# Two rows of x scaled by two engines, values and a turned tile placed elsewhere, an output in two column halves, and a short operation ahead of the centring

**Profiler page.** One profiled execution on the slowest core, in us unless ns is written; L12 is line 12 of the kernel. 1 busy time (PEld: TensorE's weight loads), 2 busy tenths in 40 slices (PEclk: granted clock), 3 DMA queues, 4 the chain that ended last, 5 costly groups with the idle time before them and its releaser, 6 DMA issues.

```text
span 181.8 us, 3915 instructions; the slowest of 8 cores (180.1 to 181.8 us)
## 1 busy us (share of the span) xinstructions
PE 163.8 (90%) x1304; PEld 129.1 (71%) x1304; DVE 129.2 (71%) x473; ACT 103.8 (57%) x343; POOL 53.3 (29%) x57
## 2 busy tenths in 40 slices
PE   6697989999999989887979999997999999999960
PEld 6677988876488459646769888886987787556520
DVE  0667569968655996968784666674851789999963
ACT  2147722987762646896472653635342499999610
POOL 3200000583370269272630000000002085676202
PEclk9999999999999999999999999999999999999997
DMA  6999999999950187000617789685000000000011
GB/s 192 206 322 287 268 307 322 292 282 337 315 142 6 26 263 218 18 0 5 161 73 182 220 227 227 186 273 219 0 4 2 0 0 2 5 0 4 2 58 58
DMA packets 8903, 25.95 MB, mean 143 GB/s; under 512 B 1076, under 2 KB 2868, under 8 KB 8628
## 3 DMA queue, kind: packets, MB, share of 16 engines
q1 hardware_dynamic: 8884, 25.72, 47.8%
HBM read 25.06 MB, written 0.66 MB: 141 GB/s over the span
## 4 chain that ended last, share of the span: by engine, by line
PE 49%; DVE 15%; DMA 14%; ACT 8%; issue 7%; POOL 3%; SPq 2%; POOLq 1%; DVEq 0%; ACTq 0%
PE ps L1110 31%; DMA stage<-in_units 10%; PE ps L1220 6%; DMA cols<-in_cols 5%; ACT t L553 4%; DVE w_lo L290 3%; PE ps L1206 3%; DVE t L849 2%; PE ps L1274 2%; PE ps L1309 2%; PE ps L1188 2%; DVE ps L831 2%; PE ps L1244 2%; POOL t L345 2%; SPq L298 2%
## 5 line engine op out<-in xcount | busy, mean ns | idle before, releaser
L553 ACT ACTIVATE t<-t,neg_max 128x128 f32<-128x128 f32 x128 | 49.6, 390 | 7.9 <-DVE neg_max L849 7.7
L345 POOL TENSOR_TENSOR t<-t,recip 128x512 f32<-128x512 f32 x30 | 31.0, 1040 | 58.0 <-DVE recip L733 55.6
L286 ACT CAST w_hi<-stage 128x1024 fp32r<-128x1024 f32 x22 | 22.9, 1048 | 18.3 <-DMA stage<-in_units 18.2
L1110 PE MATMUL ps<-xT_hi,w_hi 128*128 128x256 f32 x96 | 26.6, 284 | 1.3 <-ACT kT_cross L541 1.3
L290 DVE TENSOR_TENSOR w_lo<-stage,w_hi 128x1024 fp32r<-128x1024 f32 x22 | 26.6, 1218 | 1.2 <-ACT w_hi L286 1.2
L1110 PE MATMUL ps<-xT_hi,w_lo 128*128 128x256 f32 x96 | 26.5, 284 | 0.4 <-DVE w_lo L290 0.3
L1110 PE MATMUL ps<-xT_lo,w_hi 128*128 128x256 f32 x96 | 26.3, 284 | 0.0
L459 POOL TENSOR_TENSOR X<-X,rows 128x512 f32<-128x512 f32 x8 | 11.0, 1385 | 47.8 <-PE ps L1095 45.9
L553 ACT ACTIVATION_READ_ACCUMULATOR t<-t,neg_max 128x1 f32 x128 | 24.1, 188 | 0.0
L1220 PE MATMUL ps<-ident,t 128*128 128x128 f32 x124 | 18.9, 279 | 2.0 <-ACT pT L331 1.1
L1220 PEld LDWEIGHTS ps<-ident,t 128*128 128x128 f32 x124 | 13.9, 141 | 8.7 <-issue 4.5
(11 more groups left out here) (109 smaller groups left out, 283.9 us busy)
## 6 DMA issues: line engine op xcount, KB each, us to landing
stage<-in_units SPq DMA_DIRECT2D x22, 512.0 KB, 6.3
w_plain<-in_units SPq DMA_DIRECT2D x11, 512.0 KB, 7.9
k_blocks<-in_units SPq DMA_DIRECT2D x4, 512.0 KB, 12.6
rows<-in_rows SPq DMA_DIRECT2D x1, 1280.0 KB, 18.2
rows<-in_rows SPq DMA_DIRECT2D x1, 1024.0 KB, 17.0
rows<-in_rows SPq DMA_DIRECT2D x1, 576.0 KB, 7.7
z<-in_x SPq DMA_DIRECT2D x1, 512.0 KB, 4.1
t<-in_ctx SPq DMA_DIRECT2D x1, 512.0 KB, 6.4
```

What stands on the lines that cost most here:

```text
L286: nc.scalar.copy(w_hi[:, n % RING, :], stage[:, n % STAGES, :]).then_inc(unit_high, 1)
L345: multiply(tn, tn, recip[:, at % T_RING, :].unsqueeze(2).to_broadcast([P, QUAD, P]), ALU.mult).then_inc(probs_done, 1)
L553: ins = nc.scalar.activation(tn, tn, ACT.Exp, bias=neg_max[:, at % T_RING, i:i + 1], scale=-1.0, accum_out=sums[:, at % T_RING, i:i + 1])
L1110: mm = nc.tensor.matmul(dst, stationary[s], moving[m], start=first and n == 0, stop=last and n == len(passes) - 1)
```

**Timings so far.**

- time, median of 2 runs: 184.94 us (184.64 to 185.23)
- the profiled execution: its time: 183.76 us
- its span, slowest core: 181.8 us (cores 180.1 to 181.8)
- granted clock of the cores: 0.985 to 0.997
- PE busy: 163.8 us, 90%
- DVE busy: 129.2 us, 71%
- ACT busy: 103.8 us, 57%
- POOL busy: 53.3 us, 29%
- chain of waits, by engine: PE 49%, DVE 15%, DMA 14%, ACT 8%, issue 7%, POOL 3%
- chain of waits, largest lines: PE L1110 31%, DMA stage<-in_units 10%, PE L1220 6%, DMA cols<-in_cols 5%

**Task.**

```python
def _L0_xattn_ref(hidden_states, encoder_states, ltor_mask, cross_mask, ...):
    ln_out = layernorm(hidden_states, ln1_s, ln1_b)
    q, k, v = jnp.split(ln_out @ w_qkv + b_qkv, 3, axis=-1)
    ctx = merge_heads(attention(split_heads(q), split_heads(k), split_heads(v), ltor_mask))   # 16 heads of 32
    x = hidden_states + ctx @ w_ao + b_ao
    ln_out = layernorm(x, ln2_s, ln2_b)
    q = ln_out @ w_q + b_q
    kv = encoder_states @ w_kv + b_kv
    ...
    x = x + merge_heads(attention(...)) @ w_co + b_co
    ln_out = layernorm(x, ln3_s, ln3_b)
    return x + gelu(ln_out @ w1 + b1) @ w2 + b2

def _L1_xattn_ref(hidden_state, encoder_hidden_state, mask, Wq, bq, Wk, bk, Wv, bv, Wo, bo, gamma, beta):
    q = hidden_state @ Wq + bq                  # 32 heads of 16, 8 heads of keys and values
    ...
    x = (softmax(q k / sqrt(HD) + mask) v) @ Wo + bo + hidden_state
    return (x - mean) * rsqrt(var + EPS) * gamma + beta
```

**Modification.**

- Start: of the two halves of x, DVE scales and shifts one and also rounds its high part; ACT scales and shifts the other and rounds it. The first weight piece is rounded after that.
- `scores` waits for the queries of one group of heads at a time.
- `values(GROUPED, 1)` is cut in two, one half on either side of `attend(CROSS, 0)`; DVE takes the second half's result after `row_max(CROSS, 5)`.
- The turn of cross tile 4 stands between the second and third quarter of the cross output of sequence 0. Its copy moves from ACT to DVE.
- The exponentials of the first grouped tile go by head.
- The last output is made in two column halves in two banks, each added and measured by itself.
- In the last two layer norms DVE does a reciprocal of one column before it centres the row.

```diff
--- before.py
+++ after.py
@@ -56,8 +56,9 @@
 PT_RING = 4
-KEPT_BY_DVE = (7, 8, 9, 15, *range(16, 30))
+KEPT_BY_DVE = (7, 8, 9, 12, 15, *range(16, 30))
 LAST_CROSS = TILES[CROSS] - 1
+BY_HEAD = (FIRST_TILE[CROSS] + TILES[CROSS] // B, FIRST_TILE[GROUPED])
 VALUE_WIDTH = {SELF: 32, CROSS: 32, GROUPED: 48}
@@ -163,6 +164,7 @@
         mean_var = sb("mean_var", [P, B, 4])
+        spacer = sb("spacer", [P, 1])
 
@@ -176,7 +178,7 @@
         x_loaded = [sem(f"x_loaded{b}") for b in range(B)]
-        rows_shifted = sem("rows_shifted")
+        rows_shifted, late_rows_shifted = sem("rows_shifted"), sem("late_rows_shifted")
         ctx_loaded = sem("ctx_loaded")
@@ -193,10 +195,11 @@
         early_normed, early_row_made = sem("early_normed"), sem("early_row_made")
+        left_made, left_added, left_stats = sem("left_made"), sem("left_added"), sem("left_stats")
         made = {kind: sem(f"{kind}_made") for kind in ("ctx", "row", "k", "q", "v", "out")}
...
         kept = {kind: sem(f"{kind}_kept") for kind in ("ctx", "row", "k", "q", "v", "out")}
-        row_high, o_kept = sem("row_high"), sem("o_kept")
+        first_row_high, row_high, o_kept = sem("first_row_high"), sem("row_high"), sem("o_kept")
         kept["o"] = o_kept
@@ -518,7 +521,7 @@
                 if ph == SELF:
-                    act.wait_ge(rows_shifted, b + 1)
+                    act.wait_ge(late_rows_shifted, 1)
                     source = x_plain[:, :, every_other(b)]
@@ -543,12 +546,13 @@
                 at = FIRST_TILE[ph] + n
-                by_head = (ph, n) == (CROSS, TILES[CROSS] // B)
+                by_head = at in BY_HEAD
                 if not by_head:
...
                     if by_head:
-                        act.wait_ge(*((head_max, i + 1) if i < QUAD - 1 else (max_done, at + 1)))
+                        heads = (QUAD - 1) * BY_HEAD.index(at) + i + 1
+                        act.wait_ge(*((head_max, heads) if i < QUAD - 1 else (max_done, at + 1)))
                     tn = t[:, at % T_RING, i, :]
@@ -567,13 +571,22 @@
 
+            def scale_and_shift_late():
+
+                job = ("row", SELF, 1)
+                act.wait_ge(made["row"], count(job))
+                for c in range(C):
+                    ins = nc.scalar.activation(x_plain[:, c, every_other(1)], bank(job)[:, c * P:(c + 1) * P],
+                                               ACT.Identity, bias=col("ln_b", SELF, c), scale=col("ln_s", SELF, c))
+                ins.then_inc(late_rows_shifted, 1)
+
             keep_ctx(0)
             keep_ctx(1)
-            high_of_rows(SELF, 0)
+            act.wait_ge(cols_loaded, 16)
+            scale_and_shift_late()
+            keep_keys(CROSS, 0)
+            high_of_rows(SELF, 1)
             round_unit(act, 0)
-            high_of_rows(SELF, 1)
-            act.wait_ge(cols_loaded, 16)
-            keep_keys(CROSS, 0)
             keep_keys(CROSS, 1)
@@ -616,7 +629,6 @@
             exponentials(CROSS, 7)
-            keep_turned(act, nc.scalar.copy, CROSS, 4)
             keep_turned(act, nc.scalar.copy, CROSS, 5)
@@ -691,10 +703,6 @@
 
-            def statistics(ph, b):
-                moments(ph, b)
-                center(ph, b)
-
             def normalise(ph, b):
@@ -721,7 +729,10 @@
                 job = ("row", ph, b)
-                dve.wait_ge(row_high, (B if ph == MLP else 0) + b + 1)
+                if (ph, b) == (SELF, 0):
+                    dve.wait_ge(first_row_high, 1)
+                else:
+                    dve.wait_ge(row_high, 1 if ph == SELF else 2 + b)
                 here = every_other(b) if ph == SELF else tokens(b)
@@ -761,6 +772,35 @@
                 nc.vector.tensor_copy(oT[:, B - 1, 2:4, :], chunks(ps[:, 1, 0:2 * P])).then_inc(late_o_kept, 1)
+
+            def let_root_begin(ph, b):
+
+                dve.wait_ge(eps_added, ln_at(ph, b) + 1)
+                nc.vector.reciprocal(spacer[:, :], minus_half[:, :])
+
+            def last_norm():
+
+                b, at, job = B - 1, ln_at(GROUPED, B - 1), ("out", GROUPED, B - 1)
+                dve.wait_ge(bias_added, at + 1)
+                for half in range(2):
+                    here = slice(half * D // 2, (half + 1) * D // 2)
+                    dve.wait_ge(*((made["out"], count(job)) if half else (left_made, 1)))
+                    nc.vector.tensor_tensor(z[:, b, here], (ps[:, 1, :] if half else bank(job))[:, 0:D // 2],
+                                            X[:, b, here], ALU.add).then_inc(kept["out"] if half else left_added, 1)
+                    dve.wait_ge(*((kept["out"], count(job)) if half else (left_added, 1)))
+                    nc.vector.bn_stats(stats[:, b, half, :],
+                                       z[:, b, here]).then_inc(stats_done if half else left_stats, 1)
+                dve.wait_ge(left_stats, 1)
+                dve.wait_ge(stats_done, at + 1)
+                dve.wait_ge(rstd_done, at - 1)
+                nc.vector.bn_aggr(mean_var[:, b, 0:2],
+                                  stats[:, b, :, :].rearrange("p h s -> p (h s)")).then_inc(aggr_done, 1)
+                dve.wait_ge(aggr_done, at + 1)
+                nc.vector.tensor_scalar(mean_var[:, b, 2:3], mean_var[:, b, 1:2], EPS[GROUPED], None,
+                                        ALU.add).then_inc(eps_added, 1)
+                let_root_begin(GROUPED, b)
+                center(GROUPED, b)
+                normalise(GROUPED, b)
 
@@ -782,6 +822,7 @@
                                         ALU.add).then_inc(eps_added, 1)
+                let_root_begin(MLP, b)
                 center(MLP, b)
@@ -793,7 +834,7 @@
 
-                dve.wait_ge(row_high, 2 * B + 1)
+                dve.wait_ge(row_high, 2 * B)
                 for half, source in enumerate((bank(("row", MLP, B - 1)), ps[:, 3, :])):
@@ -851,7 +892,7 @@
                         neg_max[:, at % T_RING, i:i + 1])
-                    if i < QUAD - 1 and (ph, n) == (CROSS, TILES[CROSS] // B):
+                    if i < QUAD - 1 and at in BY_HEAD:
                         ins.then_inc(head_max, 1)
@@ -872,7 +913,8 @@
             scale_and_shift(SELF, 0)
-            scale_and_shift(SELF, 1)
+            dve.wait_ge(rows_shifted, 1)
+            nc.vector.tensor_copy(xT[0][:, :, every_other(0)], x_plain[:, :, every_other(0)]).then_inc(first_row_high, 1)
             low_of_rows(SELF, 0)
@@ -958,14 +1000,15 @@
             mask_scores(CROSS, 5)
+            row_max(CROSS, 5)
             keep_values(GROUPED, 1)
-            row_max(CROSS, 5)
             mask_scores(CROSS, 6)
...
             row_max(CROSS, 7)
+            keep_turned(dve, nc.vector.tensor_copy, CROSS, 4)
             reciprocals(CROSS, 6)
@@ -1071,9 +1114,7 @@
             normalise(GROUPED, 0)
-            add_output(GROUPED, 1)
-            statistics(GROUPED, 1)
-            normalise(GROUPED, 1)
+            last_norm()
 
@@ -1132,7 +1173,11 @@
             def keys(ph, m):
-                pe.wait_ge(row_high if ph == SELF else kept["ctx"], B)
+                if ph == SELF:
+                    pe.wait_ge(first_row_high, 1)
+                    pe.wait_ge(row_high, 1)
+                else:
+                    pe.wait_ge(kept["ctx"], B)
                 project_columns(("k", ph, m), m, xT if ph == SELF else [cT], slice(0, TOK), made["k"])
@@ -1159,6 +1204,17 @@
 
+            def values_in_part(b, half):
+
+                job = ("v", GROUPED, b)
+                dst = bank(job) if half else claim(job)
+                weights = unit_there(pe, ("kv", GROUPED, 0))
+                for c in range(2 * half, 2 * half + 2):
+                    mm = multiply(dst[:, 0:P], [cT[:, c, tokens(b)]], [w[:, (C + c) * P:(C + c + 1) * P] for w in weights],
+                                  c == 0, c == C - 1)
+                if half:
+                    mm.then_inc(made["v"], 1)
+
             def project_output(ph, b):
@@ -1171,18 +1227,26 @@
                 pe.wait_ge(o_kept, outputs_kept(ph, b, c))
-                mm = multiply(bank(("out", ph, b)), [oT[:, b, c, :]], [w[:, (c % 2) * D:(c % 2 + 1) * D] for w in weights],
-                              c == 0, c == C - 1)
+                if (ph, b) == (GROUPED, B - 1):
+                    for half, dst in enumerate((bank(("out", ph, b)), ps[:, 1, :])):
+                        at = (c % 2) * D + half * D // 2
+                        mm = multiply(dst[:, 0:D // 2], [oT[:, b, c, :]], [w[:, at:at + D // 2] for w in weights],
+                                      c == 0, c == C - 1)
+                        if c == C - 1 and not half:
+                            mm.then_inc(left_made, 1)
+                else:
+                    mm = multiply(bank(("out", ph, b)), [oT[:, b, c, :]],
+                                  [w[:, (c % 2) * D:(c % 2 + 1) * D] for w in weights], c == 0, c == C - 1)
                 if c == C - 1:
...
                 wait(pe, max_done, FIRST_TILE[ph] + QUAD * b)
```

(17 more changed lines are left out.)

**Predicted.** The prediction took the kernel as one long relay, mostly PE at 90% busy, with a weight-bound MLP stretch. Gains of 0.8 + 0.5 + 0.3 + 0.4 + 0.1 = 2.1 us, 1.8 kept, gave 183.1 us, range 182.0 to 184.6.

**Outcome.** Change in run time: -0.62%.

The changed kernel takes 183.77 us (median of 39 runs) where the kernel before takes 184.98 us (38 runs beside it): a ratio of 0.9938, 95% interval 0.9914 to 0.9963, so 1.15 us less (0.7 to 1.6). The forecast was 183.1 us from 184.94 us, 1.8 us less.

The account below looks back on a forecast made before the run.

Parts of the forecast that it names:

- The kernel is a relay, and a gain at the front stays: Whole kernel: shortened hand-overs reach the end; the MLP's weight-bound stretch moves earlier as a whole and does not swallow the gain.
- Opening: Start of the kernel: four scalings moved from DVE to ACT make the first piece's low part ready near 15.2 us, 0.8 us sooner.
- First scores: First scores: three quarters go ahead while PE would idle 0.58 us for the last queries; masks move along, 0.5 us gained.
- Cross output: Before the cross output: half of the values fills PE's idle 0.74 us, 0.3 us gained.
- Inverse roots: Cross norm and end: root let ahead ends some 0.4 us sooner, centring moves back by the reciprocal; 0.2 us gained each.
- Last output in column halves: Last output: left half ready about 0.5 us sooner, right half no sooner; 0.1 us gained.
- waits further on: Later in the kernel: some of the summed 2.1 us is lost to waits, so 1.8 us is kept.

**Why the prediction was right, and its gain too large.**

The main cause of the outcome: the change shortens the way of a core by 1.5 us in the mean (1.1 to 1.9), by letting ScalarE (ACT) and VectorE (DVE) share the scaling of x at the start, by letting three quarters of the first scores go ahead, and by smaller gains in the cross output and the norms. The shared opening alone is worth 0.8 us in the rows and 0.96 us (0.6 to 1.3) with the old opening put back. The measured time falls by 1.15 us (0.7 to 1.6). It is the time of the slowest of eight cores, and the slowest is mostly a core whose TensorE clock fell, which gains less: in the traces of the changed kernel, cores at half clock in the opening ended 2.3 us after the others. Cores with a mean clock of 0.9865 and above fell by 1.41 us (1.1 to 1.7), those below it by 0.45 us (0.0 to 0.9). In 28 executions of the changed kernel the slowest core had a clock below 0.9865 in 19, though only 31 of their 224 cores did.

The forecast was a time within 2% of the one before, at 183.1 us in a range of 182.0 to 184.6, and 183.77 us lies in it. The range was wide, from 0.3 to 2.9 us less, so that it says little of the steps. Step by step:

- The kernel is a relay, and a gain at the front stays: held. The median core was 1.28 us ahead at the first attended values, 1.31 at the end of the cross attention and 2.08 at the end. The MLP, where weight transfers limit some cores, did not swallow it; the extra 0.6 us there lies within the 2 us by which that stage varies from core to core, and is not put down to the change.
- Opening, 0.8 us forecast from DVE's scaling being halved: on cores at full clock the way from the start of the scaling to the first pass with a low weight part fell from 5.49 to 4.70 us (medians), 0.8 us. The pass itself came 1.1 us sooner, at 14.78 us instead of 15.86, the rest being inputs that landed sooner. With the opening of before put back the mean core was 0.96 us longer than in a kernel that kept the new one and took the first cross keys later on ACT. But the forecast took every core to be like the one that was read, at full clock, and there this step failed. On a core where PE had idled 2.22 us for the encoder states (ctx), the clock was 0.50, PE turned the second half of x late, and ACT, which now scales that half, could only begin at 11.65 us; the low pass came at 16.59 us. From the start of the scaling it took 5.7 us there, and 5.7 to 7.0 us on the five such cores traced. The kernel before met the same half clock on one core and was not delayed (15.87 us, 5.49 us from the start of the scaling), as DVE's longer scaling hid it. So the change trades slack against a slow PE for time at full clock.
- First scores, 0.5 us forecast from the idle before them: 0.33 us in the rows at full clock (from the first low pass to the attended values 24.22 us, 24.55 before). Starting early also stretches the scores, since the last group waits as long as ever: the masks start 1.64 us after the first score instead of 1.24. With the wait for all queries put back, on a chip whose clock is 0.81 there, the same way was 0.47 us longer in the traces, and the mean core 0.92 us (0.5 to 1.3), in which the waits of the cross attention's scores are contained.
- Cross output, 0.3 us forecast from half of the values filling an idle stretch: 0.18 us. The idle 0.74 us before the output is gone, but PE, which no longer has that half ahead of the attended values, idles 0.54 us there for ACT's copy.
- Inverse roots, 0.4 us forecast for the two: 0.28 us. The root fell from 0.99 to 0.55 us at both places, yet the way from the statistics to the normed row shortened by only 0.16 us in the cross norm (2.38 to 2.22) and 0.12 us at the end (2.22 to 2.10), because the centring, now behind a reciprocal, ends after the root. The Trainium skill, page "SBUF — State Buffer", section "Who interferes with whom", says that a DVE instruction with two SBUF inputs contends with a GpSimd one that reads SBUF, and that the order of issue decides which is blocked. The trace agrees for the root: 0.55 us where it starts first, 0.99 where the centring does. It shows no block of the centring when that comes second: 0.73 us against 0.74.
- Last output in column halves, 0.1 us forecast: 0.04 us (from PE's end to the aggregation 1.48 us before, 1.44 now). Both halves are finished within the same last quarter, so there is little to overlap.

Added up at full clock: 0.79 + 0.33 + 0.18 + 0.28 + 0.04 = 1.6 us, against a forecast sum of 2.1 and a measured 1.5 us in the mean core. The opening was priced right, and the four others together 0.5 us too high. The 1.8 us kept was thus 0.3 us too much for the mean core, and 0.65 us too much for the time. The forecast took off 0.3 us for waits further on; what is seen instead is that the terms were smaller, and that the slowest core loses in the opening.

What is shown and what is not: that low-clock cores gain less is measured, and that half clock in the opening goes with a late low pass and a late end is read on 14 cores; that the kernel before hides the half clock rests on one core. That the time falls by less than the mean core is in keeping with this, but 1.15 us (0.7 to 1.6) and 1.50 us (1.1 to 1.9) overlap. That PE's idle stretch before the ctx is what drops the clock is read from traces, and the attempt to take that stretch away with ten more transposes met a chip on which the drop did not occur. On that chip, a kernel like the changed one but for ACT's order took 0.9901 of the time before (0.9864 to 0.9938), about 1.9 us less. Taking the cross keys later on ACT brought no gain that could be seen where the half clock did occur (the mean core 0.09 us longer, -0.6 to 0.8).

**What to carry to other kernels.**

When the time is that of the slowest of several cores, read every core's clock and span before pricing a change, and ask what the new order waits for on a core whose PE runs at half clock: here, moving half of a job to an engine that must first wait for PE shortened the opening by 0.8 us on the good cores and not on the slow ones. Letting pieces go ahead of a wait is worth less than the piece, for the last piece still waits; look at when the consumer starts, not the producer. A slowed instruction on POOL beside DVE can be freed by a tiny DVE instruction ahead of the big one, but count the big one's delay.

**What the runs showed of the hardware.**

- The half clock in the opening is a matter of the chip and the moment: of the changed kernel three of eight cores had it in one trace, two of four cores with a mean clock above 0.965 in a second and none of two in a third; and in four close variants none of 32 cores on one chip. On seven cores of three kernels it came with PE idle for 1.90 to 3.32 us for the ctx, on an eighth with an idle 2.15 us for the weights of the cross keys; a core of the kernel before fell at 16 us after an idle 1.60 us that ended with ACT emptying the bank of the cross keys. The fall could lag: on the core with 3.32 us idle the clock was still 1.00 from 7 to 9 us and 0.62 from 9 to 12.
- On one chip all cores of four traces had 0.81 for 11 to 15 us in all between 20 and 40 us, and again later. The kernel before took 187.05 us there (median), 2.1 us more than the 184.98 beside the changed kernel.
- Four scalings of 128x128 take ACT 1.52 us and DVE 1.37 us, so the split of the scaling was nearly even.
